# Second attention of a two-layer gated block: earlier scores, other order of values and sums, queries placed by TensorE

## The diff under test

- The first three blocks of scores (both of sequence 0, the first of sequence 1) and the first maxima are issued inside the feed-forward's last experts. Both blocks of sequence 0's scores and its first turned block use the two ring banks instead of an area.
- The order behind it is written out for sequences 0 to 2; the warming matmuls before the first maxima and most of the others are left out, one group of 12 stays.
- From sequence 3 the values of b - 2 come before the maxima of b, the scores of b + 1 after them, and the sums of b - 2 behind the scores.
- The sums are made in four rows per group instead of in all 32 (`row_of` for `col_sel`). ScalarE copies values and sums out of PSUM; VectorE turns the sums, takes a reciprocal of 16 columns and turns it back with each value repeated over 8 rows; GpSimd multiplies (VectorE for the last sequence).
- The second half's queries are brought into the 32-row layout by TensorE (`spread_queries`) and ScalarE (`place_queries`) instead of through memory. Keys and the first half's queries still go through memory, in another layout with the rows for the maximum sent along, so that one transfer brings them back where four did.
- Some steps of the feed-forward's routing and the first half's queries are issued one place earlier.

```diff
-    for b in range(B):
-        uses.append(("m", b))
-        uses += {0: [("t", 2, 1)], 3: [("w", 3)], 7: [("y1", 0, 0), ("y1", 0, 1)]}.get(b, [])
-        uses.append(("o", b - 2) if b > 1 else ("w", b))
-        uses += [("q1", 1)] if b == 0 else []
+        uses += {0: [("y0", 1, 0)], 1: [("y0", 1, 1)], 4: [("t", 1, 1)], 5: [("l", 0, 1)], 10: [("t", 2, 0), ("q1", 0)],
+                 13: [("a", 0, 0), ("a", 0, 1)], 14: [("a", 1, 0), ("a", 1, 1)], 15: [("m", 0)]}.get(n, [])
+    uses += [("a", 2, 0), ("a", 2, 1), ("w", 0), ("t", 2, 1), ("m", 1), ("q1", 1), ("o", 0), ("m", 2)]
+    uses += [("p", i) for i in range(4)]
+    for b in range(3, B):
+        uses += [("m", 7), ("y1", 0, 0), ("y1", 0, 1), ("o", 5)] if b == 7 else [("o", b - 2), ("m", b)]
     uses += [("o", B - 2), ("t", 3, 0), ("o", B - 1), ("l", 1, 0)]
     uses += [("y1", 1, 0), ("y1", 1, 1), ("g", 0), ("b", 1), ("t", 3, 1)]
...
-AREAS = [("s", 0, 0), ("s", 0, 1)]
-for seq in range(B):
+
+SPARE = [("s", 0, 0), ("s", 0, 1), ("t", 0, 0)]
+AREAS = [("s", 1, 0), ("s", 1, 1), ("t", 0, 1)]
...
         gateT = q1_hi
-        pair_raw = ctx_f[:, 0:(C1 - 1) * P].rearrange("p (c n) -> p c n", n=P)
-        pair_sel = ctxT_lo[:, 0:(C1 - 1) * P].rearrange("p (c n) -> p c n", n=P)
+        sel_raw = ctx_f[:, 0:(C1 + 1) * P].rearrange("p (c n) -> p c n", n=P)
+        sel = ctxT_lo[:, 0:(C1 + 1) * P].rearrange("p (c n) -> p c n", n=P)
...
-            spread(col_sel_sb[:].rearrange("p i n -> p (i n)"), col_sel, 4 * P, in_wv1)
             sp.dma_start(gw_sb[1][:], gw1).then_inc(in_r1, 16)
             spread(gb_sb[1][:], gb1, E1, in_r1)
             spread(rev_sb[1][:], rev1, E1, in_r1)
...
+                             ).then_inc(sent, 16)
+
+            def place_heads(dst, dram, moved):
+                sp.dma_start(dst.bitcast(F32), dram.rearrange("i p t -> p i t")).then_inc(moved, 16)
...
+            send_heads(k_dram, 3, k1_hi, row_sent)
+            send_heads(q_dram, 3, k1_lo[:, 0:HALF], row_sent)
             sp.wait_ge(row_sent, 32)
             wait_full(sp, ("v", STEPS - 1, 1))
...
-                send_heads(q_dram[h], 1, q1_hi[:], q_sent[h])
-                sp.wait_ge(q1_los, h + 1)
-                send_heads(q_dram[h], 2, q1_lo[:], q_sent[h])
-                sp.wait_ge(q_sent[h], 48)
-                for w in range(2):
-                    tok = slice(2 * P * w, 2 * P * (w + 1))
-                    place_heads(q1s[:, :, half(h)][:, :, tok], q_dram[h][:, :, tok], slice(0, 2 * P), q_moved[2 * h + w])
+            sp.wait_ge(q1_his, 1)
+            send_heads(q_dram, 0, q1_hi[:], q_sent)
+            send_heads(q_dram, 1, q1_hi[:], q_sent)
+            sp.wait_ge(q1_los, 1)
+            send_heads(q_dram, 2, q1_lo[:], q_sent)
+            sp.wait_ge(q_sent, 48)
+            for w in range(2):
+                tok = slice(2 * P * w, 2 * P * (w + 1))
+                place_heads(q1s[:, :, tok], q_dram[:, :, tok], q_moved[w])
             ot = out.rearrange("b t d -> t b d")
             for k in range(4):
...
                                 ).then_inc(shifted, 1)
+
+            def normalise1(b):
+                pool.wait_ge(o_sum1, 3 * (b + 1))
+                g.tensor_tensor(oT1[:, batch(b)], o_sb[:, b % 2, 0:P], R1[:, b % 2], ALU.mult).then_inc(o_done1, 1)
...
-            for b in range(2):
+            for b in range(4):
                 const(row_of[:, b, b:b + 1], 1.0)
...
                     hook()
+                if b > 1:
+                    normalise1(b - 2)
+            normalise1(B - 2)
             best_difference(1, 0)
...
 
+            def place_queries(i):
+                name = ("p", i)
+                wait_full(act, name)
+                sc.activation(q1s[:, i, half(1)], ring(name), ACT.Copy).then_inc(placed, 1)
+
             def exp1(b, j):
-                slot, k = area("t", b, j)
-                act.wait_ge(slot_full[slot], k + 1)
+                wait_area(act, "t", b, j)
                 if b > 2:
                     wait_full(act, ("o", b - 3))
                 elif b == j == 0:
                     act.wait_ge(full[USE["y0", 1, 1] % 2], USE["y0", 1, 1] // 2 + 1)
-                ins = sc.activation(PT1[b % 3][:, 2 * j:2 * j + 2], SLOT[slot][:].rearrange("p j (i q) -> p j i q", i=4),
+                ins = sc.activation(PT1[b % 3][:, 2 * j:2 * j + 2], area("t", b, j)[:].rearrange("p j (i q) -> p j i q", i=4),
                                     ACT.Exp)
                 ins.then_inc(expd1, 1)
+
+            def copy_outputs(b):
+                name = ("o", b)
+                wait_full(act, name)
+                if b > 1:
+                    act.wait_ge(o_done1, b - 1)
+                sc.activation(o_sb[:, b % 2], ring(name)[:, 0:2 * P], ACT.Copy).then_inc(o_copied, 1)
 
             def silu_1(n):
...
-            hooks = {5: [lambda: xnT_hi_copy(1, 1)],
+            hooks = {4: [lambda: xnT_hi_copy(1, 1)],
...
-                     4: [pair_rows]}
-            for b in range(B):
+            exp1(0, 0)
+            exp1(0, 1)
+            xnT_hi_copy(2, 1)
+            queries1(1)
+            copy_outputs(0)
+            exp1(1, 0)
+            exp1(1, 1)
+            for i in range(4):
+                place_queries(i)
+            hooks = {2: [lambda: split_f1(0), lambda: split_f1(1)], 3: [lambda: split_f1(2), lambda: split_f1(3)]}
+            for b in range(2, B):
                 for hook in hooks.get(b, ()):
                     hook()
+                if 2 < b < B - 1:
+                    copy_outputs(b - 2)
                 exp1(b, 0)
                 exp1(b, 1)
+            copy_outputs(B - 3)
+            copy_outputs(B - 2)
             xnT_hi_copy(3, 0)
+            copy_outputs(B - 1)
             hooks = {1: [lambda: gates_hi(0)], 2: [lambda: xnT_hi_copy(3, 1)], 5: [lambda: gates_hi(1)]}
...
             def max1(b, j):
-                slot, k = area("s", b, j)
-                dve.wait_ge(slot_full[slot], k + 1)
+                wait_area(dve, "s", b, j)
                 ins = v.tensor_reduce(NM[:].rearrange("p (j r) -> p j r", r=32)[:, 2 * j:2 * j + 2, 24:28],
-                                      SLOT[slot][:].rearrange("p j (i k) -> p j i k", i=4), X, ALU.max, negate=True)
+                                      area("s", b, j)[:].rearrange("p j (i k) -> p j i k", i=4), X, ALU.max, negate=True)
                 ins.then_inc(maxed1, 1)
 
             def shift1(b):
                 name = ("m", b)
                 wait_full(dve, name)
-                if b % 2 == 0:
-                    dve.wait_ge(q_moved[b // 2], 64)
+                wait_queries(dve, b)
                 v.tensor_tensor(q1s[:, :, batch(b)], q1s[:, :, batch(b)].bitcast(F32),
                                 ring(name)[:, 0:P].unsqueeze(1).to_broadcast([P, 4, P]), ALU.add).then_inc(shifted1, 1)
 
             def normalise1(b):
-                name = ("o", b)
-                wait_full(dve, name)
-                if b:
+                dve.wait_ge(o_copied, b + 1)
+                v.transpose(sumT[:], o_sb[:, b % 2, P:2 * P].rearrange("p (c r) -> p c r", r=32)).then_inc(o_sum1, 1)
+                dve.wait_ge(o_sum1, 3 * b + 1)
+                v.reciprocal(rsum1[:], sumT[:, :, 0:4]).then_inc(o_sum1, 1)
+                dve.wait_ge(o_sum1, 3 * b + 2)
+                if b > 1:
+                    dve.wait_ge(o_done1, b - 1)
+                v.transpose(R1[:, b % 2].rearrange("p (c i d) -> p c i d", c=4, i=4),
+                            rsum1[:].unsqueeze(3).to_broadcast([P, 4, 4, DH1])).then_inc(o_sum1, 1)
+                if b == B - 1:
+                    dve.wait_ge(o_sum1, 3 * (b + 1))
                     dve.wait_ge(o_done1, b)
-                v.reciprocal(R1[:], ring(name)[:, P:2 * P]).then_inc(o_sum1, 1)
-                dve.wait_ge(o_sum1, b + 1)
-                ins = v.tensor_tensor(oT1[:, batch(b)], ring(name)[:, 0:P], R1[:], ALU.mult)
-                ins.then_inc(o_done1, 1)
+                    v.tensor_tensor(oT1[:, batch(b)], o_sb[:, b % 2, 0:P], R1[:, b % 2], ALU.mult).then_inc(o_done1, 1)
...
             hooks = {0: [lambda: residual(0, 1, 0)], 1: [lambda: residual(0, 1, 1), lambda: stats_after(1, 1)],
-                     3: [lambda: normed(1, 1)], 4: [lambda: xnT_lo_copy(1, 1)],
-                     5: [lambda: route_best(0, 1, (0,))], 6: [lambda: route_best(0, 1, (1,))],
-                     7: [lambda: stats_of_sum(0), lambda: route_gates(0, 1)], 8: [lambda: normed(2, 0)],
-                     9: [lambda: xnT_lo_copy(2, 0)], 10: [lambda: queries1(0)]}
+                     2: [lambda: normed(1, 1)], 3: [lambda: xnT_lo_copy(1, 1)],
+                     4: [lambda: route_best(0, 1, (0,))], 5: [lambda: route_best(0, 1, (1,))],
+                     6: [lambda: route_gates(0, 1)], 7: [lambda: stats_of_sum(0)], 8: [lambda: normed(2, 0)],
+                     9: [lambda: xnT_lo_copy(2, 0), lambda: queries1(0)], 12: [lambda: max1(0, 0)],
```

(230 more changed lines are left out.)

42 lines of the change are left out of this document (18 added, 24 removed).

## The program it belongs to

```python
# x, ctx: (8 sequences, 128 tokens, 128), float32
x = x + tanh(g_xattn[0]) * xattn0(layernorm(x), ctx, mask)   # 16 heads of 64, causal
x = x + tanh(g_ffn[0])   * moe0(layernorm(x))                # 8 experts of 256 and 4 zero experts, top 2
x = x + tanh(g_xattn[1]) * xattn1(layernorm(x), ctx)         # 16 heads of 8
x = x + tanh(g_ffn[1])   * moe1(layernorm(x))                # 8 routed and 2 shared experts of 64

def xattn1(query, ctx):
    q = (query @ Wq.T + bq).reshape(b, -1, 16, 8)
    k = (ctx @ Wk.T + bk).reshape(b, -1, 16, 8)
    v = (ctx @ Wv.T + bv).reshape(b, -1, 16, 8)
    attn = softmax(einsum('bqhd,bkhd->bhqk', q, k) / sqrt(8))
    out = einsum('bhqk,bkhd->bqhd', attn, v).reshape(b, -1, 128)
    return out @ Wo.T + bo
```

## Baseline

| | before |
|---|---|
| time, median of 3 runs | 275.26 us (273.01 to 275.41) |
| profiled execution, own time | 273.14 us |
| its span | 271.1 us |
| TensorE matmul busy | 247.6 us (91%) |
| VectorE busy | 190.0 us (70%) |
| ScalarE busy | 110.5 us (41%) |
| GpSimd busy | 69.6 us (26%) |
| last chain, share of the span | PE 66%, DVE 16%, issue 5%, DMA 4%, ACT 4%, POOL 2% |

### Profiler output for the unedited kernel

One profiled execution on the slowest core, in us unless ns is written; L12 is line 12 of the kernel. 1 busy time (PEld: TensorE's weight loads), 2 busy tenths in 40 slices (PEclk: granted clock), 3 DMA queues, 4 the chain that ended last, 5 costly groups with the idle time before them and its releaser, 6 DMA issues.

```text
span 271.1 us, 7236 instructions
## 1 busy us (share of the span) xinstructions
PE 247.6 (91%) x2956; PEld 210.0 (77%) x2956; DVE 190.0 (70%) x478; ACT 110.5 (41%) x187; POOL 69.6 (26%) x83
## 2 busy tenths in 40 slices
PE   8879989899999999989999998998798988879992
PEld 3558878788998888769999997997576877757881
DVE  1537798967365989896256586438788998879753
ACT  2565545544441554323134453430636454221220
POOL 2355393445433533340010031001122001111000
PEclk9999999999999999999999999999999999999998
DMA  6519600030000000598499100340052000000011
GB/s 200 188 45 321 175 1 4 2 157 4 0 2 2 1 2 7 87 147 308 189 169 171 49 0 0 118 116 1 2 174 63 2 2 5 0 0 4 8 30 41
DMA packets 14705, 18.98 MB, mean 70 GB/s; under 512 B 2384, under 2 KB 11472, under 8 KB 14544
## 3 DMA queue, kind: packets, MB, share of 16 engines
q1 hardware_dynamic: 14528, 18.26, 25.6%
q10 hardware_dynamic: 144, 0.26, 0.5%
HBM read 13.80 MB, written 4.72 MB: 68 GB/s over the span
## 4 chain that ended last, share of the span: by engine, by line
PE 66%; DVE 16%; issue 5%; DMA 4%; ACT 4%; POOL 2%; SPq 1%; DVEq 0%
PE OC L1130 9%; PE MB L1090 5%; PE MB L980 5%; PE SP L1051 5%; PE OC L1073 5%; PE TP L1060 4%; PE MB L982 4%; PE MB L981 4%; PE TP L1243 3%; PE MB L1202 2%; PE MB L1206 2%; PE OC L1079 2%; DMA w_raw<-in_w 2%; PE SP L982 2%; PE SP L980 2%
## 5 line engine op out<-in xcount | busy, mean ns | idle before, releaser
L398 POOL TENSOR_TENSOR S_sb<-S_sb,nmax 128x512 f32<-128x512 f32 x32 | 33.2, 1039 | 38.9 <-DVE nmax L701 38.9
L798 DVE SCALAR_TENSOR_TENSOR x_sb<-OC,gate,x_sb 128x128 f32<-128x128 f32 x64 | 18.0, 345 | 26.8 <-PE OC L1130 26.8
L1130 PEld LDWEIGHTS OC<-f_w,hid 128*128 128x128 f32 x256 | 30.9, 192 | 1.4
L692 DVE TENSOR_TENSOR S_sb<-SP,maskb 128x512 f32<-128x512 f32 x32 | 21.9, 686 | 13.5 <-PE SP L1051 13.3
L1130 PE MATMUL OC<-f_w,hid 128*128 128x128 f32 x256 | 31.0, 275 | 0.0
L701 DVE TENSOR_REDUCE nmax<-S_sb 128x4 f32<-128x512 f32 x32 | 22.0, 686 | 1.1
L507 ACT ACTIVATE PT<-TP 128x512 f32<-128x512 f32 x32 | 19.0, 593 | 7.8 <-PE TP L1060 7.7
L1060 PE MATMUL TP<-id_sb,S_sb 128*128 128x128 f32 x128 | 19.6, 275 | 2.4 <-POOL S_sb L398 2.4
L368 POOL TENSOR_SCALAR var_eps<-mv 128x4 f32<-128x4 f32 x8 | 2.0, 245 | 70.9 <-DVE mv L646 70.9
L1073 PE MATMUL OC<-PT,arena_f 128*32 128x128 f32 x512 | 17.6, 275 | 2.3 <-issue 1.7
L1060 PEld LDWEIGHTS TP<-id_sb,S_sb 128*128 128x128 f32 x128 | 14.9, 141 | 5.6 <-POOL S_sb L398 3.9
(11 more groups left out here) (187 smaller groups left out, 582.5 us busy)
## 6 DMA issues: line engine op xcount, KB each, us to landing
arena_f<-in_zeros SPq DMA_DIRECT2D x1, 2048.0 KB, 14.5
w_raw<-in_w SPq DMA_DIRECT2D x4, 384.0 KB, 4.0
k_dram<-f_r SPq DMA_DIRECT2D x3, 512.0 KB, 13.9
arena_r<-k_dram SPq DMA_DIRECT2D x4, 384.0 KB
arena_r<-q_dram SPq DMA_DIRECT2D x16, 96.0 KB
ew_raw<-in_f0w SPq DMA_DIRECT2D x1, 1024.0 KB, 6.0
f_w<-in_f0w SPq DMA_DIRECT2D x1, 1024.0 KB, 9.8
row_dram<-f_r SPq DMA_DIRECT2D x2, 512.0 KB, 3.1
```

The costliest lines, as they stand in the source:

```text
L398: g.tensor_tensor(S_sb[:, b], S_sb[:, b], nmax[:, b].unsqueeze(2).to_broadcast([P, H4, P]), ALU.add).then_inc(shifted, 1)
L692: v.tensor_tensor(S_sb[:, b].rearrange("p (r a) k -> p r a k", r=2), SP[:, :, 2 * P * b:2 * P * (b + 1)].rearrange("p r (a k) -> p r a k", ...
L1130: ins = mm(OC[:, n % 2, batch(t)], hid[:, n % 2, c, batch(t)], f0_w2[:, e, c, :], start=(c == 0), stop=(c == 1))
```

## Measured

Change in run time: -1.2%.

The kernel takes 272.1 us (median of 20 runs, 268.36 to 274.91) against 274.08 us before (20 runs): ratio 0.9878, 95% interval 0.9847 to 0.9909, or 3.3 us less. The ratio leaves out the runs of each kernel that lie over 1.5% above its fastest, nine of the changed kernel's 20 and three of the other's; by the medians of all runs the gain is 2.0 us. The profiled execution took 270.25 us, its span is 268.5 us.

What follows compares the result with a forecast made beforehand. TensorE bounds the feed-forward, and VectorE and TensorE are both nearly full in the loop. Gains of 3 + 0.5 + 1.7 less 1 make 4.2 us, so 271.0 us from 275.26, range 267.8 to 274.8.

Steps and rivals of the forecast that it cites:

- What bounds: TensorE bounds the feed-forward, busy 55.31 of 56.50 us; from 205 to 222 us VectorE and TensorE are both nearly full.
- Entry, forecast 3 us: Start of second attention: early scores lengthen the feed-forward 2.3 us, but warming matmuls go and sequence 0 turns sooner; gains 3 us.
- queries, forecast 0.5 us: Second half's queries: eight matmuls and four ScalarE copies replace the way through memory before sequence 4's scores; gains 0.5 us.
- Loop, forecast 3.85 us a sequence and 1.7 us in all: Steady loop: shorter VectorE normalisation and values filling the exponential's wait cut 4.25 to about 3.85 us, 1.7 over four sequences.
- The 1 us taken off for new waits: Allowance against the gains, no place named: new waits cost 1 us.
- The strongest way to the slower side: First half's queries land behind their scores, TensorE stalls 3 us, sums gain nothing: 277.5 us; slower by over 1%, chance 0.09.

## Looking back

### Why the prediction was right

The forecast was 271.0 us from 275.26, 4.2 us less: 3 for an earlier entry into the second attention, 0.5 for placing the second half's queries, 1.7 for a shorter loop, minus 1 for new waits. Measured were 272.1 us, by the ratio 3.3 us less and by the medians of all runs 2.0. Main cause of the gain: the second attention's chain of scores, maxima, shift and turned scores starts earlier and turns faster. In the traces the turned scores of sequence 3 come 3.0 us earlier (204.9 for 207.9), the period of the loop falls from 4.25 to 3.84 us, and those of sequence 6 come 4.6 us earlier. At the full clock, which the change reached in two runs, the whole gain is about 4.5 us; what is missing from that is TensorE's clock, for which the sum had no term. That the forecast holds is in part luck, since two of its terms missed in opposite directions.

- **What bounds.** It was said that TensorE is full in the feed-forward and that both engines are nearly full in the loop. Right: with the three blocks of scores and the first maxima behind the feed-forward again, its last matmuls ended 2.2 us earlier (2.3 were forecast), and in the loop TensorE is now busy 11.20 of 11.20 us. Against the kernel before the feed-forward grew by only 1.05 us, since a wait of 1.19 us inside it is gone, which the forecast had not counted.
- **Entry, forecast 3 us, and queries, forecast 0.5 us.** The sum nearly holds: 3.0 us by sequence 3. The split was not as forecast. The turned scores of sequence 2 come 3.9 us earlier (198.96 for 202.87), and with or without the placing they stand 1.7 us behind the maxima before them, so this is the entry's. Between them and those of sequence 3 lie 5.93 us where it was 5.05, so 0.9 us are given back where 0.5 were to be gained: what of the placing stands there takes 0.93 us (2.01 us to the next values, 1.08 in the kernel without it). Still the placing is needed. With the queries of the second half taken through memory again, TensorE stood 1.95 us before the scores of sequence 4; the one run at an equal granted clock took 1.1 us more, and the ratio was 1.0% higher (0.9978 for 0.9878). By the traces an earlier entry alone would have run into that wait, since these queries hang on the end of the feed-forward, so the two gains are not independent terms. With the first scores put behind the feed-forward again the kernel took 279.5 us; in that arrangement one block waits for the other's maximum and the clock is at half for twice 10 us, so it is no size for the term. What the entry is worth in time by itself stays open.
- **Loop, forecast 3.85 us a sequence and 1.7 us in all.** Measured 3.84, and 1.5 us from sequence 3 to 6. The two reasons given, less work on VectorE and values to fill the wait for the exponential, are not two shares of it. With the old order and the new normalisation the period was 4.25 us, with VectorE idle 0.47 us of each; that kernel took 271.8 to 272.4 us at the clock at which the change takes 270.3, and its ratio was 1.0009. With the new order and the old normalisation TensorE waited 0.97 and 1.66 us for the bank that values and sums sit in, and the kernel took 281.5 us, with its clock at half for some 27 of them. What the prediction did not see is that the copy to on-chip memory gives this bank back, and that the new order rests on it in this arrangement of banks.
- **The 1 us taken off for new waits.** About right: 0.9 us. Between the turned scores of sequences 6 and 7 lie 3.59 us, before 2.71, at the full clock in both. TensorE idles 0.56 us there for VectorE's maxima and 0.53 us for its shift, before only one piece of 0.53 us. The strongest way to the slower side did not open: the first half's queries were there in time, since the scores at 176.2 us stand right behind the matmul before them.
- **What the sum left out: the clock.** The change took out 50 of 62 warming matmuls and put nothing on TensorE's clock. At the full clock it took 268.4 us, against about 272.9 before; in 18 of its 20 runs the clock was lower, at 0.985 it took 270.3 us, and at 0.965 to 0.972 273.2 to 274.9. In the profiled run TensorE is granted 1.2 GHz from about 188.8 to 192.2 and from about 219.6 to 223.0 us, behind pieces of 0.5 to 1.24 us in which it idled. By the traces the first drop costs about 0.65 us: from the last turned block of sequence 0 to the maxima of sequence 2 10.53 us pass, and 9.88 in the kernel with the old order in the loop, which is the same up to there and kept its clock. The second costs about 1.5 us: from the turned scores of sequence 7 to the start of the second sums behind them 4.78 us pass, before 3.27. Together that is near the 1.9 us between 268.4 and 270.3.
- **What brings the clock down stays open.** Idle pieces alone do not decide it. The kernel before idled 1.29 us at 196.8 us without a drop in its profiled run. And the kernels with the old order in the loop and with the queries through memory, in which TensorE does the same as in the change up to there, idled 1.25 and 1.24 us at 188.5 us and kept the clock at 1.00, where the profiled run of the change lost it. The Trainium skill, "TensorE: Matmul & The Clock Gate", section "A second HAM failure mode: psum-queue depth-cycling", tells of a matmul kernel that idles briefly between groups of matmuls and whose clock goes down and up for it. The two drops in the profiled run of the change agree with that. Two more do not: with 18 warming matmuls added both were gone, but the clock was at 0.50 from about 199.2 to 209.5 us, behind 2.3 us in which TensorE was busy without a gap, and with 30 added it was from about 200.5 to 207.3, behind 6 us of that. Both begin in or just behind the placing of the second half's queries, which is new in this change, and so does a drop in the kernel with the old order in the loop; whether the placing has a part in them was not tested. With warming matmuls added, 6 of 10 runs stood at 0.994 or more against 2 of 20, with ratios of 0.988 and 0.9837; that is a hint and no proof.

### What to carry to other kernels

When a loop runs at the sum of a chain over two engines, find other work that is ready and put it into the wait, and ask which buffer that work needs first: here the reordering gained 0.4 us a round and rested on a 0.4 us copy that freed the PSUM bank. Count two stages whose ends meet at one wait, here scores and the second half's queries, as one term. And where warming matmuls are taken out or waits moved, list the granted clock of every run beside its time: the same kernel took 268.4 us at 0.999 and 273.2 to 274.9 at 0.965 to 0.972, a spread as large as the whole gain. Look for the drops in more than one profile, too: filling the two idle pieces that one profiled run pointed at took these drops away and left a longer one elsewhere.

### What the runs showed of the hardware

- TensorE's granted clock fell to 0.50 behind idle pieces of 0.5 to 2.6 us inside stretches that are otherwise full, but not each time: behind one and the same piece of 1.24 or 1.25 us at 188.4 to 189.0 us it fell in two profiled runs and stayed in two. In two kernels it fell behind 2.3 and 6 us without any gap. The time of one and the same kernel then spreads over 268.4 to 274.9 us.
- With the queries through memory, three stores and then the first of two loads of 512 KB were done 7.2 us behind the queries' low part; before, three stores and then the first four of eight loads of 96 KB took 8.5 us. Issuing took 0.92 us for the two loads and 4.30 us for the eight, and the way was shorter though more bytes had to come.
- A reciprocal of 128x16 took 253 ns on VectorE, one of 128x128 about 955. By these two an estimate is 6.3 ns a column, so some 150 ns of the small one are not its columns.
